# A perceiver block on eight cores: context by key taken less its last key, that key's rows spread by the host, and one weight loaded in another place

## What was changed

The host hands over the last key's row of each batch entry repeated for all 128 partitions (last0 to last3, 128 KB each). GpSimd subtracts it from the context by key before the split. As a row's probabilities sum to 1, the weighted context is then the sum over the first 256 keys of probability times difference, plus the last key's context itself, which VectorE adds as one value per partition. The turns and copies of the last key's probabilities go. The weighted context uses two PSUM banks in turn. ScalarE makes the first by-key high part ahead of the casts of query keys 4 and 5. The loads are in another order: last0 and ctx0 ahead of ctxT2, each further last ahead of its ctx, and k1 ahead of wv.

```diff
@@ -166,7 +166,7 @@
         turned, in_turned = region("turned_probabilities", 8 * KC * P, [
             (f"pT_{part}{i}", [P, KC, 2, P], F32R) for part in ("hi", "lo") for i in range(2)])
         pT_hi, pT_lo = turned[:2], turned[2:]
-        last_probs = [sb(f"last_probs{i}", [P, 2 * P]) for i in range(2)]
+        (last_rows,), in_last_rows = region("last_rows", TB * D, [("last_rows", [P, TB, D])])
         (zT,), in_zT = region("weighted_context", DC * H * P, [("zT", [P, DC, H, P])])
         oT = sb("oT", [P, PAIRS, P])
 
...
@@ -174,13 +174,11 @@
         aT = sb("aT", [P, DC, NS])
 
         a_rows, diag = in_ctx_raw([("a_rows", [P, 3, DC, NCH, P], F32), ("diag", [P, DC, NCH, P], F32)])
-        wc = sb("wc", [P, DC, D])
+        wc, skip, x1c = in_last_rows([("wc", [P, DC, D], F32), ("skip", [P, D], F32), ("x1c", [P, D], F32)])
         wout_c = sb("wout_c", [P, DC, D])
         wout_mean = sb("wout_mean", [P, DC])
         bout_c = sb("bout_c", [P, D])
         bout_mean = sb("bout_mean", [P, 1])
-        skip = sb("skip", [P, D])
-        x1c = sb("x1c", [P, D])
 
         x1, x1b, xn2, sp, delta, rx1T, rT, tri_b = in_ctx(
             [(n, [P, D], F32) for n in ("x1", "x1b", "xn2", "sp", "delta")]
...
@@ -214,7 +212,7 @@
 
         ps = stack.enter_context(nc.psum_tensor("ps", [P, 8, 512], F32))
 
-        Z, Z_END, LAST = 6, 3, 7
+        Z_BANK = [6, 7]
         X2T_BANK = [2, 3]
         Q_BANK = [4, 5, 4, 5]
         QK_BANK = [6, 7, 2, 3, 4, 5, 6, 7]
...
@@ -255,11 +253,7 @@
 
         def context_bank(u):
 
-            return Z_END if u == UNITS - 1 else Z
-
-        def last_turned_place(u):
-
-            return bank(LAST, 2 * P, (u % 2) * 2 * P) if u else bank(5, 2 * P, 2 * P)
+            return Z_BANK[u % 2]
 
         def bank(i, n=512, at=0):
             return ps[:, i, at:at + n]
...
@@ -284,10 +278,12 @@
         def _(sync):
             loads = [(rows_all[:], "rows"), (wq[:, 0], "wq0"), (wq[:, 1], "wq1"), (wkT[:, 0:2], "wk0"),
                      (wq[:, 2], "wq2"), (ctxT_raw[:, 0], "ctxT0"), (wkT[:, 2:4], "wk1"), (wq[:, 3], "wq3"), (ctxT_raw[:, 1], "ctxT1"),
-                     (wkT[:, 4:], "wk2"), (ctxT_raw[:, 2], "ctxT2"), (ctx_raw[:, 0], "ctx0"),
-                     (ctxT_raw[:, 3], "ctxT3")] + [(ctx_raw[:, b], f"ctx{b}") for b in range(1, TB)]
-            loads += [(wv[:], "wv"), (wo[:], "wo"), (masks_all[:], "tri"), (wxT[:], "wxT"), (wdt[:], "wdt"),
-                      (wout[:], "wout"), (k1[:], "k1"), (k0[:], "k0"), (k2[:], "k2")]
+                     (wkT[:, 4:], "wk2"), (last_rows[:, 0], "last0"), (ctx_raw[:, 0], "ctx0"), (ctxT_raw[:, 2], "ctxT2"),
+                     (ctxT_raw[:, 3], "ctxT3")]
+            for b in range(1, TB):
+                loads += [(last_rows[:, b], f"last{b}"), (ctx_raw[:, b], f"ctx{b}")]
+            loads += [(k1[:], "k1"), (wv[:], "wv"), (wo[:], "wo"), (masks_all[:], "tri"), (wxT[:], "wxT"), (wdt[:], "wdt"),
+                      (wout[:], "wout"), (k0[:], "k0"), (k2[:], "k2")]
             for dst, src in loads:
                 sync.dma_start(dst, ins[src]).then_inc(sig[f"{src}_in"], 16)
             for dst, src in ((bo, "bo"), (bdt, "bdt"), (dskip, "dskip"), (bout, "bout")):
...
@@ -322,6 +318,13 @@
                 pool.wait_ge(sig["ctxT_hi"], b + 1)
                 context_low(ctxT_raw, ctxT_hi, ctxT_lo, b, "ctxT")
 
+            def by_key_difference(b):
+
+                pool.wait_ge(sig[f"ctx{b}_in"], 16)
+                pool.wait_ge(sig[f"last{b}_in"], 16)
+                pool.tensor_tensor(ctx_raw[:, b], ctx_raw[:, b], spread(last_rows[:, b], 1, KC), ALU.subtract) \
+                    .then_inc(sig["ctx_diff"], 1)
+
             def by_key_low(b):
 
                 pool.wait_ge(sig["ctx_hi"], b + 1)
...
@@ -337,11 +340,16 @@
                 pool.tensor_scalar(w1[:, c, :], k1[:, c, :], sign1[:, 0:1], sign1[:, 1:2], ALU.mult, ALU.add) \
                     .then_inc(sig["w1_pool"], 1)
 
-            for b in range(TB - 1):
-                by_channel(b)
+            by_channel(0)
+            by_channel(1)
+            by_key_difference(0)
+            by_channel(2)
             by_key_low(0)
-            by_channel(TB - 1)
-            for b in range(1, TB):
+            by_channel(3)
+            by_key_difference(1)
+            by_key_low(1)
+            for b in range(2, TB):
+                by_key_difference(b)
                 by_key_low(b)
             pool.wait_ge(sig["a_ready"], 1)
             pool.wait_ge(sig["ident_set"], 1)
...
@@ -483,33 +491,25 @@
             def turn_probs(u):
 
                 pe.wait_ge(sig["probs_ready"], u + 1)
-                if u <= 1:
-                    queries_left(6 + 2 * u)
+                if u == 0:
+                    queries_left(6)
                 if u >= 1:
                     pe.wait_ge(sig["pT_lo"], KC * u)
-                    pe.wait_ge(sig["last_ready"], u)
                 pr = probs[u % PB]
                 for k in range(KC):
                     for gi in range(2):
                         last = pe.transpose(turned_place(u, k)[:, gi * P:(gi + 1) * P], pr[:, gi, k * P:(k + 1) * P], ident)
-                    if u or k == 0:
-                        last.then_inc(sig["p_turned"], 1)
-                for gi in range(2):
-                    last = pe.transpose(last_turned_place(u)[:, gi * P:(gi + 1) * P],
-                                        pr[:, gi, SK - 1:SK].to_broadcast([P, P]), ident)
-                last.then_inc(sig["last_turned"], 1)
+                    last.then_inc(sig["p_turned"], 1)
 
             def weighted_context(u):
                 b, half = unit(u)
-                if u == 0:
-                    queries_left(7)
+                if u <= 1:
+                    queries_left(7 + u)
                 if half == 0:
                     pe.wait_ge(sig["ctx_lo"], b + 1)
                 pe.wait_ge(sig["pT_lo"], KC * (u + 1))
-                if 1 <= u < UNITS - 1:
-                    pe.wait_ge(sig["zT_ready"], u)
-                if u == UNITS - 1:
-                    pe.wait_ge(sig["probs_ready"], UNITS)
+                if u >= 2:
+                    pe.wait_ge(sig["zT_ready"], u - 1)
                 for c in range(DC):
                     last = split_two(bank(context_bank(u), 2 * P, c * 2 * P),
                                      [lambda k: ctx_hi[:, b, k, c * P:(c + 1) * P],
...
@@ -756,19 +756,10 @@
                 if u >= 2:
                     act.wait_ge(sig["z_summed"], u - 1)
                 for k in range(KC):
-                    if u:
-                        act.wait_ge(sig["p_turned"], KC * u + k)
-                    else:
-                        act.wait_ge(sig["last_turned" if k else "p_turned"], 1)
+                    act.wait_ge(sig["p_turned"], KC * u + k + 1)
                     act.copy(pT_hi[u % 2][:, k].rearrange("p g n -> p (g n)"), turned_place(u, k)) \
                         .then_inc(sig["pT_hi"], 1)
 
-            def last_probabilities(u):
-                act.wait_ge(sig["last_turned"], u + 1)
-                if u >= 2:
-                    act.wait_ge(sig["zT_ready"], u - 1)
-                act.copy(last_probs[u % 2][:], last_turned_place(u)).then_inc(sig["last_ready"], 1)
-
             def second_weights(c):
 
                 act.activation(w1[:, c, :], k1[:, c, :], ACT.Identity, scale=sign1[:, 0:1], bias=sign1[:, 1:2]) \
...
@@ -776,28 +767,25 @@
 
             def by_key_high(b):
 
-                act.wait_ge(sig[f"ctx{b}_in"], 16)
+                act.wait_ge(sig["ctx_diff"], b + 1)
                 act.copy(ctx_hi[:, b], ctx_raw[:, b]).then_inc(sig["ctx_hi"], 1)
 
             for i in range(PAIRS // 2):
                 query_keys_high(i)
+            by_key_high(0)
             query_keys_high(4)
             query_keys_high(5)
             exponentials(0, 0)
             exponentials(0, 1)
-            by_key_high(0)
             query_keys_high(6)
             query_keys_high(7)
             for s in range(1, UNITS):
                 if s == 1:
                     probs_high(0)
-                    last_probabilities(0)
                 exponentials(s, 0)
                 if s > 1:
                     probs_high(s - 1)
                 exponentials(s, 1)
-                if s > 1:
-                    last_probabilities(s - 1)
                 if s < TB:
                     by_key_high(s)
                 if s == TB:
...
@@ -808,7 +796,6 @@
                     second_weights(s - TB)
             second_weights(UNITS - TB)
             probs_high(UNITS - 1)
-            last_probabilities(UNITS - 1)
 
             act.wait_ge(sig["scores_ready"], UNITS)
             act.wait_ge(sig["k2_in"], 16)
...
@@ -983,15 +970,13 @@
                 dve.reciprocal(inv_sum[:, u % PB, :], row_sum[:, u % PB, :]).then_inc(sig["inv_ready"], 1)
                 dve.wait_ge(sig["inv_ready"], u + 1)
                 if u >= PB:
-                    dve.wait_ge(sig["last_turned"], u - PB + 1)
```

(17 more changed lines are left out.)

## The program it belongs to

```python
def xattn(query, key, value, ...):          # 16 heads of 64, 257 keys, 32 queries, D = 256
    q = (query @ Wq + bq); k = (key @ Wk + bk); v = (value @ Wv + bv)      # split by heads
    probs = softmax(q @ k.T / sqrt(64))
    return (probs @ v) @ Wo + bo

x = x + xattn(layernorm(x), ctx, ctx, ...)  # x (32, 32, 256), ctx (32, 257, 256)
x = x + selective_scan_block(layernorm(x))  # 16 states
x = x + mlp_of_signs(layernorm(x))          # 512 -> 1024 -> 1024 -> 256, weights +1 or -1
```

## The kernel as it stood

| | before |
|---|---|
| time, median of 3 runs | 92.04 us (91.99 to 92.48) |
| time of the profiled execution | 92.17 us |
| its span on the slowest core | 90.1 us (8 cores: 89.5 to 90.1) |
| TensorE matmul busy | 84.1 us, 93% |
| VectorE busy | 62.1 us, 69% |
| ScalarE busy | 59.4 us, 66% |
| GpSimd busy | 34.7 us, 38% |
| read from memory | 10.95 MB |
| granted TensorE clock, mean by core | 0.997 to 1.0 |

### One profiled run, no edit

One profiled execution on the slowest core, in us unless ns is written; L12 is line 12 of the kernel. 1 busy time (PEld: TensorE's weight loads), 2 busy tenths in 40 slices (PEclk: granted clock), 3 DMA queues, 4 the chain that ended last, 5 costly groups with the idle time before them and its releaser, 6 DMA issues.

```text
span 90.1 us, 1790 instructions; the slowest of 8 cores (89.5 to 90.1 us)
## 1 busy us (share of the span) xinstructions
PE 84.1 (93%) x644; PEld 72.7 (81%) x644; DVE 62.1 (69%) x148; ACT 59.4 (66%) x142; POOL 34.7 (38%) x38
## 2 busy tenths in 40 slices
PE   4999999989999999999999999978999999999980
PEld 1359888879999999999987878644798988999970
DVE  0284476598989788797567365886998952885850
ACT  5020440789569598898999975679999813836530
POOL 5000486668541999400000018999995000000000
PEclk9999999999999999999999999999999999999998
DMA  1989999989999976789400000000000000000001
GB/s 39 202 213 292 283 301 299 346 309 371 270 277 342 300 147 37 151 221 317 153 22 0 0 0 0 7 0 0 0 0 0 0 0 0 0 7 0 0 4 58
DMA packets 4376, 11.19 MB, mean 124 GB/s; under 512 B 496, under 2 KB 1552, under 8 KB 3856
## 3 DMA queue, kind: packets, MB, share of 16 engines
q1 hardware_dynamic: 4368, 11.08, 43.8%
HBM read 10.95 MB, written 0.13 MB: 123 GB/s over the span
## 4 chain that ended last, share of the span: by engine, by line
PE 70%; DMA 8%; ACT 7%; DVE 5%; issue 2%; SPq 2%; POOL 2%; DVEq 0%; ACTq 0%
PE ps L406 24%; PE ps L691 9%; PE ps L627 8%; DMA ctxT_raw<-in_ctxT 8%; PE ps L636 4%; PE ps L539 4%; PE ps L494 3%; PE ps L398 3%; PE ps L399 3%; SPq L292 2%; PE ps L717 2%; ACT ps L750 2%; ACT w L774 1%; PE ps L498 1%; POOL ctxT_lo L315 1%
## 5 line engine op out<-in xcount | busy, mean ns | idle before, releaser
L742 ACT CAST qk_hi<-ps 128x512 fp32r<-128x512 f32 x8 | 4.3, 589 | 9.3 <-PE ps L453 9.3
L1005 DVE SCALAR_TENSOR_TENSOR zT<-last_probs,rows,ps 128x256 f32<-128x256 f32 x16 | 7.0, 476 | 3.8 <-PE ps L406 3.8
L750 ACT ACTIVATE ps<-ps,neg_max 128x257 f32<-128x257 f32 x16 | 7.4, 465 | 3.1 <-DVE neg_max L977 3.1
L627 PE MATMUL ps<-driven,tri_b 128*128 128x256 f32 x32 | 7.6, 384 | 0.5 <-DVE driven L1093 0.4
L360 POOL TENSOR_SCALAR w<-w_raw,sign 128x2048 fp32r<-128x2048 f32 x1 | 2.0, 1967 | 15.7 <-DVE w_raw L1023 15.7
L691 PE MATMUL ps<-h,w 128*128 128x256 f32 x64 | 7.9, 283 | 0.0
L691 PEld LDWEIGHTS ps<-h,w 128*128 128x128 f32 x64 | 7.7, 188 | 0.0
L627 PEld LDWEIGHTS ps<-driven,tri_b 128*128 128x128 f32 x32 | 5.8, 190 | 2.3 <-issue 1.7
L315 POOL TENSOR_TENSOR ctx_lo<-ctx_raw,ctx_hi 128x512 fp32r<-128x512 f32 x4 | 5.1, 1279 | 6.2 <-ACT ctx_hi L780 6.2
L406 PE MATMUL ps<-ctxT_hi,qk_hi 128*128 128x258 f32 x32 | 7.3, 308 | 0.2
L970 DVE TENSOR_TENSOR qk_lo<-ps,qk_hi 128x512 fp32r<-128x512 f32 x8 | 5.2, 684 | 2.9 <-ACT qk_hi L742 2.9
(11 more groups left out here) (154 smaller groups left out, 234.5 us busy)
## 6 DMA issues: line engine op xcount, KB each, us to landing
a_rows<-in_a_rows SPq DMA_DIRECT2D x1, 1536.0 KB, 15.8
ctxT_raw<-in_ctxT SPq DMA_DIRECT2D x4, 258.0 KB, 8.7
wq<-in_wq SPq DMA_DIRECT2D x4, 256.0 KB, 5.8
ctx_raw<-in_ctx SPq DMA_DIRECT2D x4, 256.0 KB, 9.6
wv<-in_wv SPq DMA_DIRECT2D x1, 1024.0 KB, 13.8
wo<-in_wo SPq DMA_DIRECT2D x1, 1024.0 KB, 15.9
k<-in_k SPq DMA_DIRECT2D x1, 1024.0 KB, 18.6
wkT<-in_wk SPq DMA_DIRECT2D x2, 256.0 KB, 6.3
```

Source lines behind the costliest of these rows:

```text
L627: last = pe.matmul(bank(NUM_BANK[half % len(NUM_BANK)], D, j * D), tri_b[:, c * NCH + n, :], driven[c][:, :, n, :], start=True, stop=True)
L750: last = act.activation(exps, exps, ACT.Exp, bias=neg_max[:, u % PB, gi:gi + 1], accum_out=row_sum[:, u % PB, gi:gi + 1])
L1005: last = dve.scalar_tensor_tensor(zT[:, c, half * H // 2:(half + 1) * H // 2, b * L:(b + 1) * L], last_probs[u % 2][:].rearrange("p (h q) ...
```

## Timing with the edit

New time over old: 1.0205, so slower.

The changed kernel took 94.23 us, the median of 4 runs (93.59 to 99.66), beside 92.26 us for the kernel before (91.99 to 93.6). The ratio is 1.0205, with a 95% interval of 1.0148 to 1.0263: slower by about 2%, where 91.4 us had been forecast.

A forecast was written before the change was run, and what follows sets the result against it. TensorE was taken to set the time in the eight attention units. From 92.04 us, 1.9 gained and 1.3 lost at the first exponentials gave 91.4 us, between 90.4 and 92.6.

The forecast's parts named there:

- the forecast's sum: Whole kernel: 92.04 us before, less 1.9 us gained, plus 1.3 us for the late first exponentials, giving 91.4 us.
- the turns of the last key would go off TensorE's path: Eight attention units: removing two turns of 0.22 us per unit saves 1.76 us, nearly all on the path.
- a wait of 0.2: Ahead of the last unit's context: the wait there may give 0.2 us more gain.
- the first by-key cast, waiting for the subtraction, would push the first exponentials: Before the first turn: subtraction to 16.9, cast to 17.6, two casts to 18.6; the exponentials start 1.3 us later.
- The context was put at 15.6 us: Loads ahead of the first subtraction: 126 KB more after a block at hand by 15.23 puts the context near 15.6.
- GpSimd would keep up in the later units: Later units: subtraction, cast and subtraction take 3.2 us, just inside the pace of 3.33, not expected to hold TensorE.
- The way to a slower kernel that the forecast named: GpSimd falls behind, by-key casts delay exponentials, three units lose 0.5 us each; about 92.9 us, chance of slower 0.21.
- the place of the second weight's load would not matter: Load order: transfers of the second weight and the values' weight stay ahead of their readers; no cost given.

## Afterwards

### Why the prediction was wrong

The main cause of the slowdown: GpSimd's four new subtractions stand between the arrival of the context and ScalarE's by-key casts, and ScalarE works in order, so its exponentials and casts of the units wait too. As the change also puts the first of these casts ahead of the first exponentials, TensorE stands idle for 1.5 to 2.6 us ahead of the first turn of the probabilities on the eight cores profiled first, where it stood for 0.27 or 0.28. On some cores its clock then falls to half for some 3 us. Of 72 cores in 9 executions 18 had a mean clock of about 0.98, at least one in each execution, and they took 91.4 us by the median where the others took 90.2. In the kernel before, 4 of 36 executions had a single core like that.

The shares, by median spans of cores with a mean clock of 0.99 or more: 90.1 us before; 88.8 us with the turns gone, all added loads in place, the cast in its old place and no subtraction; 90.0 us with the subtractions put in; 90.2 us with the cast also ahead, which is the changed kernel. The gain of 1.3 us is taken back by 1.2 and 0.2. The times of the slowest core agree in order: the ratio to the kernel before is 0.9963 (0.9925 to 1.0002) without the subtractions, 1.0018 (0.9962 to 1.0074) with them, and 1.0205 and, measured again on another chip, 1.0123 (1.0056 to 1.019) with the cast ahead as well.

On the slowest profiled core the forecast's sum, 1.9 us won and 1.3 lost, came out as 2.21 us lost at the first turn, 0.24 won in the units, since the low clock took most of the gain there, and 0.13 lost behind them.

Point by point:

- That the turns of the last key would go off TensorE's path was right. The gain was sized at 1.9 us (eight times 0.22, and a wait of 0.2); measured from the first turn to the last context it is 1.39 us (26.81 to 25.42 on cores that kept their clock). A middle unit went from 3.55 to 3.35 us, as the removed 0.22 says, but the second unit and the last two gave less, and the 0.21 us wait ahead of the last context stayed (0.26). At the end the chain runs through VectorE, ScalarE and the making of the signed weight, not through TensorE.
- That the first by-key cast, waiting for the subtraction, would push the first exponentials was right in its mechanism and too small in its size. The context was put at 15.6 us, and the subtraction started at 15.60 to 16.70 on the eight cores. The estimate fitted the earliest core, and the latest one sets the time. The first turn was 2.21 us late on the slowest core, where 1.3 was in the sum: this term was too small by 0.9 us.
- The step that failed for good is a term that the sum did not have: what the idle time does to TensorE's clock. Core 2 stood idle for 2.56 us, was then granted 0.50 of full speed, and made 24 products in 4.38 us that take 2.96 on a core that kept its clock, and from the first turn to the last context it took 1.15 us more than that core. With the stall filled by 32 more products that are thrown away, the turn still came late, none of 48 cores lost its clock, and the ratio to the kernel before was 1.0044 (0.9981 to 1.0106). Not every fall is the change's: of nine fallen cores in three traces (two of the changed kernel, one of it with a load put back) seven fell behind this stall, and two behind a wait of about 2 us for the keys' weight that lies ahead of it. The Trainium skill, "TensorE: Matmul & The Clock Gate", section "What's actually happening", says that the low clock is the default and that activity lifts it, and names 1.2 and 2.4 GHz as the two states; the 0.50 and 1.00 that the profile grants in these stretches agree.
- That GpSimd would keep up in the later units, with 3.2 us of work in a pace of 3.33, was right for the pace and wrong in what followed from it. With the first cast alone put back, GpSimd takes 3.26 us from one subtraction to the next (second at 22.10, third at 25.36), and TensorE's pace is 3.35. But GpSimd had no gap from the arrival of the context to the end of the second subtraction at 23.4 us, and ScalarE stood 1.79 us in the second by-key cast for it, with the cast of the probabilities behind. TensorE lost 0.8 to 1.6 us ahead of the second context in place of the first turn, and the cores took 90.0 us. The way to a slower kernel that the forecast named had the right engines and a wrong place: it expected three late units, and it was one block of seven GpSimd operations at the start. The Trainium skill, "GPSIMD Engine Reference", section 3.1, gives about 2.6 cycles per element for an operation with two inputs. An estimate from that page, 512 elements at its 1.2 GHz, is 1.11 us before dispatch; the trace has 1.28 to 1.30.
- That the place of the second weight's load would not matter fits what was measured: with it put back the ratio to the kernel before was 1.0105 (0.9963 to 1.0248), again with cores at low clock.

What stays open: why TensorE's first products stay slow for longer on some cores of the two other chips, which makes them 1 to 2 us late there; why the time exceeds the slowest span by 2.4 us and not 2.0 without the subtractions; and whether the 1.3 us would be won with the subtractions kept and the second by-key cast also placed later.

### What to carry to other kernels

Work that leaves the bottleneck engine is won only if its replacement does not stand ahead of the operations that feed that engine: follow the new operation through every engine that waits for it in order, and start from the latest core's arrival, not from one core's. Count GpSimd's work as a block from the moment its data comes, since a spare 0.1 us per unit says nothing about the first units. And look at the length of each idle stretch of TensorE beside its sum. Useless work in it kept the clock up here, but it made the cores that had not fallen 0.5 us longer, and a gain in the kernel's time was not shown.

### What the runs showed of the hardware

The clock fell after quite short idle time, and not by its length alone. In the changed kernel's two profiled executions the cores that stood idle 2.43, 2.51 and 2.56 us ahead of the first turn had the clock at 0.50 afterwards, and cores that stood 1.37 to 2.23 us there kept 1.00. But two cores fell after waits of 1.94 and 2.15 us for a load, and one of the kernel with the first by-key cast put back after 2.76 us; with the second weight loaded in its old place one fell after 1.99 us at the first turn while another kept its clock after 2.29. The moment differs too. These are windows of core 2, then of core 3, in the second profile of the changed kernel: window, its length, busy us and instructions of TensorE, weight loads, VectorE, ScalarE and GpSimd, then the granted clock, the share of the transfer engines and GB/s. They show the low clock before 22 us on the first, and on the second hardly any of it by then.

```profile
20.00:22.00 2.00, 0.76 (x4) 0.76 (x5) 1.84 (x5) 1.26 (x5) 1.92 (x3) 0.65 1.05 344
22.00:24.00 2.00, 2.00 (x11) 2.00 (x10) 1.96 (x6) 1.64 (x6) 2.00 (x2) 0.50 0.94 324
```

```profile
20.00:22.00 2.00, 1.06 (x8) 1.06 (x9) 1.97 (x5) 1.50 (x5) 1.92 (x3) 0.94 1.00 323
22.00:24.00 2.00, 2.00 (x12) 2.00 (x11) 1.97 (x6) 1.25 (x6) 1.71 (x2) 0.50 1.02 315
```

The granted clock that the profile shows can read 1.00 while TensorE is slow at the start of a kernel. In the kernel without the subtractions a pair of query products took 0.63 us on core 7 where the clock reads 1.00, and 0.39 us on core 3; a pair took 0.63 us in the changed kernel where the clock reads 0.50.

VectorE's plain addition of one value per partition (L989) takes 479 ns, as long as the multiply and add with two tensors that it replaced (476 ns): leaving out an input and a multiplication saved nothing there.
